# Second attention with row maxima sent by DMA, products every second step, sums on POOL and three PSUM areas each for maxima and scores

**Profiler page.** One profiled execution on the slowest core, in us unless ns is written; L12 is line 12 of the kernel. 1 busy time (PEld: TensorE's weight loads), 2 busy tenths in 40 slices (PEclk: granted clock), 3 DMA queues, 4 the chain that ended last, 5 costly groups with the idle time before them and its releaser, 6 DMA issues.

```text
span 426.0 us, 7263 instructions
## 1 busy us (share of the span) xinstructions
PE 380.3 (89%) x2480; PEld 272.1 (64%) x2480; DVE 320.9 (75%) x581; ACT 265.2 (62%) x606; POOL 231.7 (54%) x223
## 2 busy tenths in 40 slices
PE   4899986989899999877798899999999999999995
PEld 4777975989888799764365554554555555455442
DVE  5759258769889888888577656888878888898832
ACT  2565564779887789864365844556555655655572
POOL 3171646646675566643300065686677668667751
PEclk9999996889999999999998958999999999999998
DMA  4004310711010001000000000000000000000000
GB/s 138 0 2 58 55 48 0 103 57 49 2 50 2 24 26 47 5 2 0 2 0 0 2 0 2 7 2 5 6 5 2 5 6 2 5 6 5 2 5 11
DMA packets 3444, 7.95 MB, mean 19 GB/s; under 512 B 784, under 2 KB 1424, under 8 KB 3248
## 3 DMA queue, kind: packets, MB, share of 16 engines
q1 hardware_dynamic: 3264, 7.35, 7.9%
q10 hardware_dynamic: 144, 0.14, 0.1%
HBM read 1.47 MB, written 0.59 MB: 5 GB/s over the span
## 4 chain that ended last, share of the span: by engine, by line
PE 57%; DVE 18%; ACT 8%; POOL 7%; issue 6%; SPq 2%; DMA 1%; ACTq 0%; DVEq 0%; POOLq 0%
PE ps L719 11%; PE ps L662 10%; PE ps L702 7%; PE ps L561 4%; PE ps L599 4%; PE ps L586 4%; DVE es L1218 3%; POOL rsum L409 3%; DVE small L1197 3%; POOL prob L384 3%; ACT yt L868 3%; PE ps L573 2%; PE ps L689 2%; PE ps L680 2%; PE ps L447 2%
## 5 line engine op out<-in xcount | busy, mean ns | idle before, releaser
L1197 DVE TENSOR_REDUCE small<-ps 128x1 f32<-128x512 f32 (+1 forms) x180 | 109.7, 633 | 34.3 <-PE ps L662 33.8
L953 ACT ACTIVATE ex<-ps 128x384 f32<-128x384 f32 x216 | 91.4, 495 | 61.4 <-PE ps L702 61.1
L428 POOL TENSOR_TENSOR es<-ex 128x384 f32<-128x384 f32 x58 | 60.2, 1038 | 81.4 <-PE ps L721 48.2
L662 PE MATMUL ps<-kst,qst 96*128 96x512 f32 (+1 forms) x180 | 75.2, 441 | 1.8 <-DVE small L1197 1.3
L719 PE MATMUL ps<-ex,vst 128*32 128x384 f32 x432 | 62.9, 512 | 7.7 <-DVE es L1218 7.4
L409 POOL TENSOR_TENSOR rsum<-rsum,prob 128x576 f32<-128x576 f32 x36 | 48.6, 1351 | 38.3 <-DVE rsum L1151 38.3
L431 POOL TENSOR_TENSOR es<-es,ex 128x384 f32<-128x384 f32 x58 | 60.1, 1037 | 4.6
L662 PEld LDWEIGHTS ps<-kst,qst 96*128 96x128 f32 x180 | 33.4, 195 | 44.8 <-DVE small L1197 30.4
L721 PE MATMUL ps<-es,wts 128*32 128x384 f32 x144 | 61.9, 513 | 0.0
L702 PE MATMUL ps<-qst,kst 98*128 98x384 f32 x216 | 52.5, 352 | 1.7 <-ACT qst L942 1.7
L907 ACT COPY xs<-ps 32x120 f32<-32x120 f32 (+2 forms) x144 | 37.5, 260 | 19.3 <-PE ps L586 18.0
(11 more groups left out here) (149 smaller groups left out, 593.5 us busy)
## 6 DMA issues: line engine op xcount, KB each, us to landing
prob<-prob SPq DMA_DIRECT2D x12, 252.0 KB, 2.8
mrest<-mst SPq DMA_DIRECT2D x6, 144.0 KB, 5.7
mst<-mst SPq DMA_DIRECT2D x4, 192.0 KB, 4.6
x<-in_x SPq DMA_DIRECT2D x2, 288.0 KB, 4.2
out<-res SPq DMA_DIRECT2D x12, 48.0 KB, 1.5
wts<-in_w SPq DMA_DIRECT2D x1, 512.0 KB, 5.3
wh<-wl SPq DMA_DIRECT2D x4, 108.0 KB, 4.0
wrst<-wl SPq DMA_DIRECT2D x6, 36.0 KB, 2.4
```

Source lines behind the costliest of these rows:

```text
L428: own(nc.gpsimd.tensor_tensor(v, ex[:, k % EX], ex[:, (k + 1) % EX], ALU.add))
L662: mm(ps[:, k % 2, 0:MAXU[u][1]], qst[b][0:96, q0:q0 + P], kst[b][0:96, MAXU[u][0]:MAXU[u][0] + MAXU[u][1]], start=True, stop=True).then_in ...
L953: A(ex[:, k % EX], ps[:, 3 + k % 4, 0:CH], ACT.Exp).then_inc(S["s_exp"], 1)
L1197: V.reduce_max(mx[:, n % 2, t, u:u + 1], ps[:, k % 2, 0:MAXU[u][1]], AX.X).then_inc(S["a_max"], 1)
```

**Timings so far.**

| | us |
|---|---|
| median of 3 runs (lowest, highest) | 428.37 (424.73, 429.09) |
| the profiled execution, its own time | 427.84 |
| its span | 426.0 |
| PE busy over the span | 380.3 (89%) |
| DVE, ACT, POOL busy over the span | 320.9, 265.2, 231.7 |
| from 300 to 330 us: PE, PEld, DVE, ACT, POOL busy | 28.63, 16.07, 25.58, 17.36, 21.19 |
| granted TensorE clock there, and from 250 to 270 us | 1.00, and 0.78 |
| one maximum of a unit of 512 columns on the DVE | 0.685 |
| one exponential tile on ACT | 0.49 |

**Computes.**

```python
def _L1_conv_ref(x, Wq, bq, Wk, bk, Wv, bv):
    b, c, h, w = x.shape
    n = h * w
    q = _conv1x1(x, Wq, bq).reshape(b, c, n)
    k = _conv1x1(x, Wk, bk).reshape(b, c, n)
    v = _conv1x1(x, Wv, bv).reshape(b, c, n)
    scores = jnp.einsum('bci,bcj->bij', q, k)
    attn = jax.nn.softmax(scores, axis=-1)
    out = jnp.einsum('bcj,bij->bci', v, attn)
    return out.reshape(b, c, h, w)
...
x = x + _L0_conv_ref(_gn(x), ...)
x = x + _L1_conv_ref(_gn(x), ...)
```

**Patch.**

- The high and the low maxima of a chunk are sent by two DMAs straight from their 128 partitions into rows 96 and 97 of the query operand. Six small matmuls on TensorE, a PSUM area and a copy on ACT did this before. Since a DMA writes three neighbouring columns from one partition, a unit's query tile now is every third column of the chunk.
- The weighted products are issued at every second step, for two steps at once, with a lag of three (before: each step, with a lag of two). The ring of exponentials has 18 tiles instead of 12, that of added tiles 4 instead of 2.
- The sixth step of each chunk, whose tiles were added on the DVE, is added on POOL, but for the last chunk, where the two engines alternate as before.
- PSUM areas: the units use 0, 1 and 3 instead of 0 and 1 (from unit 20 on), the score tiles 4 to 6 instead of 3 to 6.
- ACT's copy of a finished chunk's sums comes after the tenth exponential of the next chunk instead of the fifth.

```diff
--- before.py
+++ after.py
@@ -63,16 +63,16 @@
 GROUP = 3
 STEPS = JT // GROUP
 NK = NCH * B * STEPS
-SUM_DVE = 5
-EX = 12
-O_LAG = 2
+EX = 18
+ES = 4
+O_LAG = 3
 UNITS = 15
 
 
 UNITS_AT, UNITS_AHEAD = [2, 2, 3, 3, 2, 3], 5
-PARTS_AT, ROW_AT = 4, 5
-
-COPY_AT, TOQ_AT, BACK_AT = 1, 3, 4
+PARTS_AT = 4
+
+COPY_AT, TOQ_AT, BACK_AT = 9, 3, 4
 MAXU = [(0, 512), (512, 512), (1024, 512), (1536, 512), (2048, 256)]
 
 
@@ -189,7 +189,7 @@
         assert o <= o_u + 4 * 7 * N
         o = o_p
         ex = put("ex", [P, EX, CH], F32, o); o += 4 * EX * CH
-        es = put("es", [P, 2, CH], F32, o); o += 8 * CH
+        es = put("es", [P, ES, CH], F32, o); o += 4 * ES * CH
         fin = put("fin", [P, CH], F32, o); o += 4 * CH
         onorm = put("onorm", [P, IT, C], F32, o); o += 4 * IT * C
         res = put("res", [B * C, 2, CH], F32, o); o += 8 * CH
@@ -223,8 +223,7 @@
         rz = small[:, 100:118]
         mx = small[:, 120:150].rearrange("p (k t u) -> p k t u", k=2, t=IT)
         mrow = small[:, 152:158].rearrange("p (k t) -> p k t", k=2)
-        mhl = small[:, 160:172].rearrange("p (k t j) -> p k t j", k=2, t=IT)
-        mhr = small[:, 176:182].rearrange("p (k t) -> p k t", k=2)
+        mhl = small[:, 160:172].rearrange("p (k j t) -> p k j t", k=2, t=IT)
         rz2 = small[:, 186:189]
         bd6 = small[0:B * C, 184:185]
 
@@ -237,7 +236,7 @@
             "row_part", "row_sum",
             "tr_mm", "tr_copied", "col_part", "col_sum", "pv_mm", "pv_copied", "fin_mm", "x1_ready",
             "gn1_ready", "rstd1_ready", "g1_ready", "g1_high", "g1_low", "xbv_ready", "proj_mm", "proj_hi", "proj_rest", "proj_done",
-            "v_mm", "v_copied", "a_mm", "a_max", "m_parts", "m_mm", "m_row", "s_mm", "s_exp", "ex_sum", "ex_sum_dve", "o_mm", "o_copied",
+            "v_mm", "v_copied", "a_mm", "a_max", "m_parts", "m_row", "s_mm", "s_exp", "ex_sum", "ex_sum_dve", "o_mm", "o_copied",
             "ot_mm", "ot_norm", "o_back", "o_done", "out_done0", "out_done1", "dve", "pool"]}
 
         block = ctx.enter_context(nc.Block())
@@ -310,9 +309,20 @@
                         sp.dma_start(prob[0:P - WL, gi % 2, HL + 1, 1:HS + 1], src[WL:P]).then_inc(S[f"halo_hi{gi % 2}"], 16)
                     else:
                         sp.dma_start(prob[WL:P, gi % 2, 0, 1:HS + 1], src[0:P - WL]).then_inc(S[f"halo_lo{gi % 2}"], 16)
+            def maxima_to_rows(n):
+
+                b, c = divmod(n, NCH)
+                sp.wait_ge(S["m_parts"], n + 1)
+                for j in range(2):
+                    sp.dma_start(qst[b][96 + j:97 + j, CH * c:CH * c + CH].bitcast(F32), mhl[:, n % 2, j]).then_inc(S["m_row"], 16)
+
+            maxima_to_rows(0)
+            maxima_to_rows(1)
             for b in range(B):
                 for c in range(NCH):
                     n = NCH * b + c
+                    if n + 2 < NCH * B:
+                        maxima_to_rows(n + 2)
                     sp.wait_ge(S["o_done"], n + 1)
                     sp.dma_start(out_d[b].rearrange("c h w -> c (h w)")[:, CH * c:CH * c + CH],
                                  res[C * b:C * b + C, n % 2]).then_inc(S[f"out_done{n % 2}"], 16)
@@ -421,10 +431,10 @@
                 if sum_on_dve(step):
                     continue
                 k = GROUP * step
-                if step >= 2:
-                    pool.wait_ge(S["o_mm"], step - 1)
+                if step >= ES:
+                    pool.wait_ge(S["o_mm"], (step - ES) // 2 + 1)
                 pool.wait_ge(S["s_exp"], k + 2)
-                v = es[:, step % 2]
+                v = es[:, step % ES]
                 own(nc.gpsimd.tensor_tensor(v, ex[:, k % EX], ex[:, (k + 1) % EX], ALU.add))
                 own.wait()
                 pool.wait_ge(S["s_exp"], k + 3)
@@ -656,20 +666,12 @@
                 b, c = divmod(n, NCH)
                 t, u = divmod(i, 5)
                 k = 15 * n + i
-                if k >= 2:
-                    pe.wait_ge(S["a_max"], k - 1)
-                q0 = CH * c + P * t
-                mm(ps[:, k % 2, 0:MAXU[u][1]], qst[b][0:96, q0:q0 + P], kst[b][0:96, MAXU[u][0]:MAXU[u][0] + MAXU[u][1]],
+                if k == UNITS + UNITS_AHEAD:
+                    pe.wait_ge(S["proj_done"], 2 * NCH * B)
+                if last_unit_in_bank(k) >= 0:
+                    pe.wait_ge(S["a_max"], last_unit_in_bank(k) + 1)
+                mm(ps[:, unit_bank(k), 0:MAXU[u][1]], qst[b][0:96, CH * c + t:CH * (c + 1) + t - 2:IT], kst[b][0:96, MAXU[u][0]:MAXU[u][0] + MAXU[u][1]],
                    start=True, stop=True).then_inc(S["a_mm"], 1)
-
-            def max_row(n):
-
-                pe.wait_ge(S["m_parts"], n + 1)
-                if n:
-                    pe.wait_ge(S["m_row"], n)
-                for t in range(IT):
-                    last = mm(ps[96:98, 2, P * t:P * t + P], mhl[:, n % 2, t], wt("ident"), start=True, stop=True)
-                last.then_inc(S["m_mm"], 1)
 
             def sums_to_queries(n):
 
@@ -694,38 +696,37 @@
                 b, c = divmod(n, NCH)
                 k = JT * n + j
                 if j == 0:
-                    pe.wait_ge(S["m_row"], n + 1)
+                    pe.wait_ge(S["m_row"], 32 * (n + 1))
                 if k == 0:
                     pe.wait_ge(S["proj_done"], 2 * NCH * B)
-                if k >= 4:
-                    pe.wait_ge(S["s_exp"], k - 3)
-                mm(ps[:, 3 + k % 4, 0:CH], kst[b][:, P * j:P * j + P], qst[b][:, CH * c:CH * c + CH],
+                if k >= 3:
+                    pe.wait_ge(S["s_exp"], k - 2)
+                mm(ps[:, 4 + k % 3, 0:CH], kst[b][:, P * j:P * j + P], qst[b][:, CH * c:CH * c + CH],
                    start=True, stop=True).then_inc(S["s_mm"], 1)
 
             def weighted_sums(k):
 
                 n, s = divmod(k, STEPS)
-                pe.wait_ge(S["s_exp"], GROUP * (k + 1))
-                on_dve = sum(sum_on_dve(i) for i in range(k + 1))
-                if sum_on_dve(k):
+                pe.wait_ge(S["s_exp"], GROUP * (k + 2))
+                on_dve = sum(sum_on_dve(i) for i in range(k + 2))
+                if on_dve:
                     pe.wait_ge(S["ex_sum_dve"], on_dve)
-                else:
-                    pe.wait_ge(S["ex_sum"], k + 1 - on_dve)
+                pe.wait_ge(S["ex_sum"], k + 2 - on_dve)
                 if k == 0:
                     pe.wait_ge(S["v_copied"], 3)
                 if s == 0 and n:
                     pe.wait_ge(S["o_copied"], n)
-                for f in range(GROUP):
-                    mm(ps[32 * f:32 * f + 32, 7, 0:CH], vst[n // NCH][:, GROUP * s + f], ex[:, (GROUP * k + f) % EX],
-                       start=(s == 0), stop=(s == STEPS - 1))
-                mm(ps[96:128, 7, 0:CH], wt("ones")[:, 0:C], es[:, k % 2], start=(s == 0),
-                   stop=(s == STEPS - 1)).then_inc(S["o_mm"], 1)
+                for h in range(2):
+                    for f in range(GROUP):
+                        mm(ps[32 * f:32 * f + 32, 7, 0:CH], vst[n // NCH][:, GROUP * (s + h) + f],
+                           ex[:, (GROUP * (k + h) + f) % EX], start=(s + h == 0), stop=(s + h == STEPS - 1))
+                    last = mm(ps[96:128, 7, 0:CH], wt("ones")[:, 0:C], es[:, (k + h) % ES], start=(s + h == 0),
+                              stop=(s + h == STEPS - 1))
+                last.then_inc(S["o_mm"], 1)
 
             for n in range(-1, NCH * B + 1):
                 for s in range(STEPS):
                     units = [divmod(u, UNITS) for u in unit_range(n, s)]
-                    if s == ROW_AT and n + 1 < NCH * B:
-                        max_row(n + 1)
                     if units:
                         max_scores(*units[0])
                     if n < 0:
@@ -739,8 +740,9 @@
                     if n < 0:
                         for m in second_projections(s - 1) if s else []:
                             subtract_high(m)
-                    if 0 <= STEPS * n + s - O_LAG < NK:
-                        weighted_sums(STEPS * n + s - O_LAG)
+                    k = STEPS * n + s - O_LAG
+                    if k % 2 and 0 < k < NK:
+                        weighted_sums(k - 1)
                     for unit in units[2:]:
                         max_scores(*unit)
                     if n < 0 and s == 0:
@@ -769,7 +771,7 @@
 
             def sums_copy(n):
 
-                act.wait_ge(S["o_mm"], STEPS * (n + 1))
+                act.wait_ge(S["o_mm"], STEPS // 2 * (n + 1))
                 if n:
                     act.wait_ge(S["ot_mm"], n)
                 nc.scalar.copy(fin[:], ps[:, 7, 0:CH]).then_inc(S["o_copied"], 1)
@@ -935,26 +937,16 @@
             for m in second_projections(STEPS - 1):
                 low_part(m)
 
-            def max_store(n):
-
-                b, c = divmod(n, NCH)
-                act.wait_ge(S["m_mm"], n + 1)
-                nc.scalar.copy(qst[b][96:98, CH * c:CH * c + CH], ps[96:98, 2, 0:CH]).then_inc(S["m_row"], 1)
-
-            max_store(0)
-
```

(36 more changed lines are left out.)

**Outcome.** Run time went down by 1.2%.

| | before | after |
|---|---|---|
| median, us (lowest, highest; 4 runs each) | 427.8 (424.73, 429.09) | 421.75 (420.56, 423.62) |
| ratio after to before, 95% interval | | 0.9884 [0.9839, 0.9929] |
| profiled execution, span, us | 427.84, 426.0 | 423.62, 421.8 |
| a chunk in the steady part, us (mean of 7) | 14.78 | 14.16 |

A forecast was written before the change was run, and what follows sets the result against it. TensorE, busy 28.6 of 30 us, was taken to set the pace at 14.73 us a chunk. Twelve chunks' net gain of 13 us, 0.5 won at the start and 1 lost in the tail took 428.4 to about 416 us, range 406 to 431.

The forecast's parts named there:

- the net of 1.1 us a chunk: Steady second attention: 2.2 us leaving TensorE's path, less charges of 0.4 and 0.7 us; 13 us over twelve chunks.
- costs charged at 0.7 us: Per steady chunk: 0.7 us charged for the row copies, units that bunch and the DVE's backlog.
- Three switches into products: TensorE, per chunk: three of six switches go, each with about 0.3 us idle weight load before it; 0.9 us saved.
- Six small matmuls: TensorE, per chunk: the matmuls turning maxima into rows leave its path, saving about 0.6 us.
- a disaster: Strongest other way: row copies 2 us late per chunk, or stride-three query loads taking twice 0.19 us; about 434 us.
- The wait for the DVE's sum: TensorE, per chunk: the products' wait for the DVE's one sum leaves its path, saving 0.66 us.
- The late copy of the sums: Copy of finished sums moves to the tenth exponential, the step in which TensorE wants it; costs 0.4 us a chunk.
- half a microsecond: Start of the second attention, where first scores wait for a store behind ACT's projections: 0.5 us won.
- the 1 us of the forecast: Kernel's tail: about 1 us lost by the longer lag.
- The two floors: Per chunk, below TensorE's pace: POOL's six sums 12.3 us; the DVE's maxima, means and additions about 11.5 us.

**Why the prediction was wrong.**

Forecast were 416 us and 1.1 us less for a chunk of 384 queries; measured 421.75 us and 0.62 us (14.78 to 14.16). The direction was right and the time inside the range, but the gain was half of the forecast one.

The kernel became faster because TensorE waits less for the maxima on the DVE, now that their units have a third PSUM area, in a schedule whose products come in pairs and three steps late. In the 120 us from 270 on, the units' weight loads waited 14.1 us for maxima, where they had waited 19.0 us before the change. With the areas put back to two for units and four for scores they waited 26.6 us, and the gain was gone (426.24 against 426.29 us, a chunk of 14.96 us). With three areas of each kind as the only change to the kernel before, it was slower (428.74 against 426.88 us, a chunk longer by 0.28 us). So the third area needs other parts of the change, and which of them stays open. The lag of three, the longer rings and the rows by DMA were not run alone.

The step that failed is the net of 1.1 us a chunk. Three of its terms were too favourable, by 0.51, 0.38 and 0.25 us, which is more than the 0.48 us that were missed. A gain of 0.80 us that had no term, the third unit area's, stood against costs charged at 0.7 us. These prices are each from another comparison and need not add up to the last tenth.

- **Three switches into products, credited 0.9 us**, were worth 0.39: so much longer was a chunk when the products came one step at a time again. The credit counted 0.3 us of idle weight load at each switch as time of TensorE. From the first matmul of a group of products to the next unit's load, one step took 0.78 us and a pair 1.42 us, which saves 0.14 us a pair; most of the idle load passed under matmuls that were still running. The time did not show even the 0.39 us a chunk (423.92 us with single steps, 0.9885 of before), as the end of the kernel, from the tenth chunk's turning matmuls on, was 2.45 us shorter with them.
- **Six small matmuls, credited 0.6 us**, were worth 0.22 by the traces; no run put them back alone. From the first matmul that turns the means back to the next unit's load took 0.97 us before (301.28 to 302.25) and 0.75 us after (300.15 to 300.90): most of the six ran in the shadow of their neighbours. A group's busy time is not what its removal saves.
- **The strided weight loads had no term.** The prediction named them only as a disaster, should they take twice 0.19 us. They took 0.25, and that is exposed: a chunk of the changed kernel took 14.16 us with them and 13.91 us with plain loads. The kernel before lost 0.54 us a chunk when its loads alone were strided, and took 433.18 us. The changed kernel with plain loads took 416.85 us in all, 5 us less, but this is not the load's price: the profiled executions differ by 9.1 us, and 4.4 us of that lie ahead of the first score, at different granted clocks (0.97 and 0.71 in 230 to 250 us). The 0.25 us paid for the strided loads and the 0.22 us saved with the six matmuls about cancel, so the rows by DMA, which brought both, gave next to nothing in the steady part. The Trainium skill, page "SBUF — State Buffer", section "Door 1: The DMA port swizzle", asks for two hits in each line of 16 bytes for full bandwidth, and says that fp32 may be strided by up to four elements for free. At a step of three elements most lines are hit once, and this case's weight loads took 0.252 us against 0.188: the trace agrees with the first statement and not with the second, and the measurement decides.
- **The third unit area had no term either.** Moving one PSUM area from the scores to the units was worth 0.80 us a chunk net. In that stands its price: with three score areas, scores wait for ACT where two steps follow each other (0.56 us at one place in each chunk). Of what the charge of 0.7 us was for, the rows' DMAs cost nothing in the steady part, as they had 3.1 us, from 313.70 to the next chunk's scores at 316.80, and landed after 2.0. The scores waited for them only ahead of the second chunk (0.53 us) and of the last (1.30 us).
- **The wait for the DVE's sum, credited 0.66 us**, did go, but not since POOL took the sum. With the sum back on the DVE in the changed schedule, a chunk took 14.18 us and the kernel 422.07: the sum came in time. The mechanism was misread. What is left to have ended the wait is the rest of the schedule, where the products come a step later.
- **The late copy of the sums** was charged 0.4 us. That was right: one exponential earlier saved 0.37 us of a chunk and brought the kernel to 416.38 us. It explains none of the miss; but it is more than half of the gain measured, and a single constant gives it back. With plain loads and the earlier copy together, a chunk took 13.50 us and the kernel 413.13 us.
- **The ends.** From the second stage's normalisation to the first score's weight load took 34.36 us before. In the changed kernel it took 38.20 us in one execution, at a granted clock of 0.71 in 230 to 250 us, and 34.10 us, with the same instructions up to there, in the run that differed only in the sixth step's sum, at 0.93. So some 0.3 us were won at the start, where half a microsecond was forecast. The end lost more than the 1 us of the forecast: from the tenth chunk's turning matmuls to the last instruction it took 23.5 us before and 25.8 us after. Of these 2.2 us, 1.3 us lie between the tenth and the eleventh (11.03 and 12.35 us), where the 1.30 us wait for the rows' DMAs falls, and 1.25 us between the eleventh and the twelfth (7.32 and 8.57 us); what follows was 0.3 us shorter.

The two floors were named rightly: POOL's six sums take 12.3 us, and no run's chunk was shorter than 13.50 us.

**What to carry to other kernels.**

When an operand's layout changes so that a DMA can write it, price what reads it: here the rows by DMA spared TensorE 0.22 us a chunk, and 15 weight loads of a third more time each took 0.25 us. Idle time of the weight load and busy time of small matmuls are not yet time of TensorE: measure from one fixed instruction to the next, in both orders. A PSUM area moved from one producer to another is a trade between two waits, and can be a gain in one order of work and a loss in another, so test it with the order that it is for. Ask of each instruction on a side engine which wait of the pacing engine it ends; moving one copy by one place was worth more than half of all that the change brought.

**What the runs showed of the hardware.**

- A weight load of 96x128 fp32r with a step of three elements took 0.252 us, with neighbouring elements 0.188 us, as medians of 180 each, most of them at a granted clock of 1.00.
- A DMA that gathers 12 bytes from each of 128 partitions into one row landed after 2.0 us (1.9 to 2.1 over 24), less than a 36 KB copy's 2.4 us, and held its queue for 0.47 to 0.61 us.
- TensorE may count as busy for 29.75 of 30 us and still give back 0.66 of 14.16 us, when 15 weight loads become plain and one late copy comes earlier.
- The same instructions, from the normalisation to the first score's weight load, took 34.1 us at a granted clock of 0.99 in 200 to 230 us and 0.93 in 230 to 250 us, and 38.2 us at 0.85 and 0.71.
